# Turning float32 rows of the layer norms on TensorE and splitting them into float16 parts after the turn

## What was changed

The float32 rows `xn` are turned directly: TensorE multiplies them as weights by the float32 identity (12 products of 128 columns for each norm, where there were 16 float16 transposes); the channels 128 to 191 are turned twice, once into each half of the partitions. ScalarE no longer casts the rows to float16; it copies the two turned float32 banks to `x_parts` as float16. VectorE then subtracts the high parts from the banks in PSUM and writes the low parts. GpSimd's subtraction and the tiles `xh`, `xl` and `ident16` are gone.

```diff
--- before.py
+++ after.py
@@ -79,10 +79,10 @@
 ACT_AT = dict(copy1=0, x_evac=2, conv_tanh=3, scale_x=(9, 10), xc_high=4, z_evac=5, norm_apply2=5, copy2=7, gate_tanh=8, scores=9,
               delta_evac=8, bc_high=7, bc_mid=8, cw_rows=11, lift_x=(11, 12), shift_x=(13, 14), xc_copy=21, residual=3, finish=23, relu=18, abs=19,
               exp=20, ln=20, norm_apply1=22)
-DVE_AT = dict(mixer_out=1, conv=3, conv_gate=4, stats2=4, xc_low=5, z_gate=6, route_groups=9,
+DVE_AT = dict(mixer_out=1, low1=1, low2=7, conv=3, conv_gate=4, stats2=4, xc_low=5, z_gate=6, route_groups=9,
               route_experts=9, bc_rest=7, route_weights=10, bc_parts=9, steps=22, embed_out=21, stats1=21,
               step_inputs=22)
-POOL_AT = dict(inv_std2=4, norm_low2=5, with_out_b=9, inv_std1=21, norm_low1=22)
+POOL_AT = dict(inv_std2=4, with_out_b=9, inv_std1=21)
 
 
 COLS = ["in_b_x", "in_b_z", "conv_w0", "conv_w1", "conv_w2", "conv_b", "delta_b", "D_param"]
...
@@ -214,7 +211,7 @@
         winv = G[1][:, 464:464 + TT]
         pf = ctx.enter_context(nc.psum_tensor("pf", [P, 4, 512], F32))
         F = [pf[:, i, :] for i in range(4)]
-        turned = [[bank.bitcast(F16) for bank in pair] for pair in (F[0:2], G)]
+        turned = [F[0:2], G]
         up = [G if k and k % 2 == 0 else F[0:2] for k in range(EX)]
         cv = pf[:, 0:2, :].rearrange("p a b -> p (a b)")[:, 0:PK]
         zh = pg[:].rearrange("p a b -> p (a b)")[:, 0:PK]
...
@@ -267,8 +263,7 @@
         s_pow2 = sem("pow2")
         s_rs1 = sem("rs1")
         s_xn1 = sem("xn1")
-        s_xh = [sem(f"xh{i}") for i in range(2)]
-        s_xl = [sem(f"xl{i}") for i in range(2)]
+        s_x_high = [sem(f"x_high{i}") for i in range(2)]
         s_tr1 = sem("tr1")
         s_xt = [sem(f"xt{i}") for i in range(2)]
         s_in_peak = sem("in_peak")
@@ -561,19 +556,18 @@
 
             def turn(c, i, before):
 
-                pe.wait_ge(s_xh[i], c + 1)
+                pe.wait_ge([s_xn1, s_xn2][i], c + 1)
                 for sem, value in before:
                     wait(pe, sem, value)
-                pe.wait_ge(s_ident16, 1)
-                for half, src, done in ((0, xh[i], s_xl[i]), (1, xl[i], None)):
+                pe.wait_ge(s_d_diag, 1)
+                main, rest = turned[i]
+                for tt in range(TT):
+                    cols_ = slice(tt * P, (tt + 1) * P)
+                    mm(main[:, cols_], xn[i][:, tt, 0:P], ident[:], start=True, stop=True)
+                for rows, _ in halves:
                     for tt in range(TT):
-                        cols_ = slice(half * CH + tt * P, half * CH + (tt + 1) * P)
-                        nc.tensor.transpose(turned[i][0][:, cols_], src[:, tt, 0:P], ident16[:])
-                    for tt in range(TT):
-                        last = nc.tensor.transpose(turned[i][1][half * DR:(half + 1) * DR, tt * P:(tt + 1) * P],
-                                                   src[:, tt, P:D], ident16[:])
-                    if done is not None:
-                        pe.wait_ge(done, c + 1)
+                        cols_ = slice(tt * P, (tt + 1) * P)
+                        last = mm(rest[rows, cols_], xn[i][:, tt, P:D], ident[:], start=True, stop=True)
                 last.then_inc([s_tr1, s_tr2][i], 1)
 
             def embed(c, half, post):
@@ -913,21 +907,18 @@
             def norm_apply(c, i, src):
 
                 act.wait_ge([s_rs1, s_rs2][i], c + 1)
-                wait(act, s_xl[i], c)
+                wait(act, [s_tr1, s_tr2][i], c)
                 for tt in range(TT):
                     last = f(xn[i][:, tt, :], src[:, tt, :], ACT.Identity, bias=shift[i][:, tt:tt + 1],
                              scale=rstd[i][:, tt:tt + 1])
                 last.then_inc([s_xn1, s_xn2][i], 1)
 
-                act.wait_ge([s_xn1, s_xn2][i], c + 1)
-                f(xh[i][:].rearrange("p t d -> p (t d)"), xn[i][:].rearrange("p t d -> p (t d)"), ACT.Copy)\
-                    .then_inc(s_xh[i], 1)
-
             def copy_turned(c, i):
 
                 act.wait_ge([s_tr1, s_tr2][i], c + 1)
-                f(x_parts[i][:, 0:2, :], turned[i][0].rearrange("p (a b) -> p a b", a=2), ACT.Copy)
-                f(x_parts[i][:, 2, :], turned[i][1][:, 0:CH], ACT.Copy).then_inc(s_xt[i], 1)
+                for part, src in ((0, turned[i][0]), (2, turned[i][1])):
+                    last = f(x_parts[i][:, part, :], src, ACT.Copy)
+                last.then_inc(s_x_high[i], 1)
 
             def x_evac(c):
                 wait(act, s_cv2_ready, c * 2)
@@ -1221,6 +1212,14 @@
                     last = v.bn_aggr(mv[i][:, tt, :], stats[i][:, tt, :])
                 last.then_inc(mv_sem, 1)
 
+            def low_parts(c, i):
+
+                dve.wait_ge(s_x_high[i], c + 1)
+                main, rest = turned[i]
+                v.tensor_tensor(x_parts[i][:, 1, :], main, x_parts[i][:, 0, :], ALU.subtract)
+                v.tensor_tensor(x_parts[i][DR:P, 2, :], rest[DR:P, :], x_parts[i][DR:P, 2, :], ALU.subtract)\
+                    .then_inc(s_xt[i], 1)
+
             def conv(c):
 
                 for name, dst_l, src_l, done in (("conv_w0", slice(1, L), slice(0, L - 1), s_cv1_ready),
@@ -1377,6 +1376,8 @@
                 v.tensor_tensor(eg[k % 2] if k else eh[0], eq, lin, ALU.mult).then_inc(s_eg_ready, 1)
 
             def misc(slot, i, par, post, pre):
+                if pre and slot == DVE_AT["low1"]:
+                    low_parts(i + 1, 0)
                 if post and slot == DVE_AT["mixer_out"]:
                     mixer_out(i - 1, 1 - par)
                 if pre and slot == DVE_AT["conv"]:
@@ -1397,6 +1398,8 @@
                     route_weights(i - 1)
                 if pre and slot == DVE_AT["bc_rest"]:
                     split_bc(i + 1, 1 - par, 0)
+                if post and slot == DVE_AT["low2"]:
+                    low_parts(i - 1, 1)
                 if pre and slot == DVE_AT["bc_parts"]:
                     split_bc(i + 1, 1 - par, 1)
                 for k in range(EX):
@@ -1467,6 +1470,8 @@
                     dve.wait_ge(s_in_hi, i + 1)
                     v.tensor_tensor(in_lo[:, :, part], in_w[:, :, part], in_hi[:, :, part], ALU.subtract)\
                         .then_inc(s_in_ready, 1)
+                    if i == 0:
+                        low_parts(0, 0)
 
             def gate_bias():
 
@@ -1559,7 +1564,6 @@
             v.tensor_tensor(conv_bias[:], cols[:, ib:ib + 2], col_half[:, cw1:cw1 + 2], ALU.mult).then_inc(s_consts, 1)
             dve.wait_ge(s_consts, 2)
             v.tensor_tensor(conv_bias[:], conv_bias[:], col_half[:, cb:cb + 2], ALU.add)
-            v.tensor_copy(ident16[:], ident[:]).then_inc(s_ident16, 1)
             for part in range(2):
                 last = v.tensor_scalar(d_diag[:, part, :], ident[:], col(cols, "D_param", part), None, ALU.mult)
             last.then_inc(s_d_diag, 1)
@@ -1592,6 +1596,7 @@
             c = n_chunks - 1
             mixer_out(c, 1)
             norm_stats(c, 1, h1, s_h1_ready)
+            low_parts(c, 1)
             route_groups(c)
             route_experts(c)
             route_weights(c)
@@ -1616,12 +1621,6 @@
                 pool.wait_ge(pow_sem, c + 1)
                 pool.wait_ge(nm_sem, c + 1)
                 g.tensor_tensor(shift[i][:], neg_mean[i][:], rstd[i][:], ALU.mult).then_inc(rs_sem, 1)
-
-            def norm_low(c, i):
-
-                pool.wait_ge(s_xh[i], c + 1)
-                wait(pool, [s_tr1, s_tr2][i], c)
-                g.tensor_tensor(xl[i][:], xn[i][:], xh[i][:], ALU.subtract).then_inc(s_xl[i], 1)
 
             def with_out_b(c, par):
                 pool.wait_ge(s_h0_ready, c + 1)
@@ -1666,12 +1665,8 @@
             def misc(slot, i, par, post, pre):
                 if post and slot == POOL_AT["inv_std2"]:
                     inv_std(i - 1, 1)
-                if post and slot == POOL_AT["norm_low2"]:
-                    norm_low(i - 1, 1)
                 if pre and slot == POOL_AT["inv_std1"]:
                     inv_std(i + 2, 0)
-                if pre and slot == POOL_AT["norm_low1"]:
-                    norm_low(i + 2, 0)
                 for k in range(1, EX):
                     if post and slot == UP[k]:
                         expert_weigh(i - 1, k)
@@ -1683,7 +1678,6 @@
                         add_y(i, u)
                     if not post and u == LATE - 1:
                         inv_std(1, 0)
-                        norm_low(1, 0)
                     for slot in slots_of(u, post):
                         misc(slot, i, par, post, pre)
                     if u == POOL_AT["with_out_b"]:
@@ -1697,10 +1691,8 @@
                 g.tensor_tensor(w13_lo[i][:], w13_f32[i], w13_hi[i][:], ALU.subtract).then_inc(s_w13_ready, 1)
 
             inv_std(0, 0)
-            norm_low(0, 0)
             over_chunks(pool, lambda: body(0, 0, post=False), body, lambda: body(n_chunks - 1, 1, pre=False))
             inv_std(n_chunks - 1, 1)
-            norm_low(n_chunks - 1, 1)
```

(4 more changed lines are left out.)

## What the kernel has to compute

```
def _layernorm(x, eps=1e-05):
    m = mean(x, axis=-1); v = var(x, axis=-1)
    return (x - m) / sqrt(v + eps)

h = tok(x, W, b, alpha_w, alpha_a)            # 4096 tokens x 192
h = h + mixer(_layernorm(h))                  # in_proj, conv, silu, scan over 64 steps x 16 states, gate, out_proj
h = h + experts(_layernorm(h))                # sigmoid gate, 4 groups -> 2, 8 experts -> 2, silu(h1) * h3, plus a shared expert
```

## Where the time went without the edit

| | |
|---|---|
| time, median of 3 | 782.21 us |
| profiled execution, its own time | 781.55 us |
| its span | 779.8 us |
| busy: TensorE / VectorE / ScalarE / GpSimd | 599.2 / 614.5 / 485.2 / 584.7 us |
| mean granted clock of TensorE | 0.864 |
| chain that ended last: TensorE / issue / GpSimd / VectorE / ScalarE | 38 / 20 / 17 / 13 / 8 % |

### Its profile

How to read it: one execution, slowest core, us unless ns; L and a number is a source line. 1 busy time by engine, 2 the same in 40 slices (tenths; PEclk the granted TensorE clock), 3 DMA queues, 4 the chain that set the end, 5 groups by cost and what they waited for, 6 DMA issues and landing times.

```text
span 779.8 us, 11209 instructions
## 1 busy us (share of the span) xinstructions
PE 599.2 (77%) x3082; PEld 340.5 (44%) x3082; DVE 614.5 (79%) x986; ACT 485.2 (62%) x736; POOL 584.7 (75%) x499
## 2 busy tenths in 40 slices
PE   2443354878987799679977998689978985998497
PEld 2212112434653366326642564246533653465255
DVE  6878277889888997989898988898988888894142
ACT  3376589677577857777678765875777574341321
POOL 0105698788988899689969897889788988996122
PEclk9655555888999999989997999999987996799699
DMA  8323313324623362336432444234223322430021
GB/s 333 131 79 117 96 49 117 131 85 138 217 66 105 115 219 82 102 91 228 122 102 89 160 155 139 71 123 126 101 88 137 135 83 100 137 130 25 0 83 47
DMA packets 43041, 90.68 MB, mean 116 GB/s; under 512 B 5584, under 2 KB 28496, under 8 KB 41840
## 3 DMA queue, kind: packets, MB, share of 16 engines
q1 hardware_dynamic: 42992, 90.18, 34.4%
HBM read 85.57 MB, written 3.54 MB: 114 GB/s over the span
## 4 chain that ended last, share of the span: by engine, by line
PE 38%; issue 20%; POOL 17%; DVE 13%; ACT 8%; DMA 2%; SPq 1%; POOLq 1%; DVEq 0%; ACTq 0%
PE pf L552 9%; POOL hc L1645 9%; PE pg L552 7%; PE pf L795 6%; POOL work L1664 4%; PE pf L633 3%; PE pf L713 2%; PE pg L681 2%; POOL ya L1653 2%; PE pb L668 2%; PE pf L728 2%; DVE pb L1292 2%; DMA cg<-c_home 1%; ACT xn L918 1%; PE pf L726 1%
## 5 line engine op out<-in xcount | busy, mean ns | idle before, releaser
L1300 DVE TENSOR_TENSOR_SCAN hs<-decay,pb 128x512 f32<-128x512 f32 x192 | 234.4, 1221 | 43.2 <-ACT decay L1024 10.8
L1645 POOL TENSOR_TENSOR hc<-hs,cg 128x512 f32<-128x512 f32 x168 | 219.0, 1304 | 41.9 <-DVE hs L1300 34.5
L1653 POOL TENSOR_TENSOR ya<-ya,hc 128x512 f32<-128x512 f32 x144 | 183.5, 1275 | 11.3
L795 PE MATMUL pf<-w,work 128*128 128x192 f32 x576 | 107.7, 331 | 5.2 <-POOL work L1664 5.1
L1664 POOL TENSOR_TENSOR work<-work,cwg 128x512 f32<-128x512 f32 x64 | 81.4, 1273 | 32.1 <-DMA cwg<-cw_home 18.5
L1292 DVE TENSOR_TENSOR pb<-pb,ut 128x512 f32<-128x512 f32 x128 | 87.8, 686 | 20.1 <-PE pb L668 16.1
L795 PEld LDWEIGHTS pf<-w,work 128*128 128x128 f32 x576 | 96.6, 191 | 15.9 <-POOL work L1664 8.4
L1021 ACT ACTIVATE decay<-dt,a_neg 128x504 f32<-128x504 f32 x128 | 89.9, 705 | 5.0 <-DVE hs L1300 3.3
L552 PE MATMUL pf<-x_parts,w_hi 128*128 128x512 f16 x240 | 75.7, 430 | 8.8 <-DVE work L1377 5.1
L668 PE MATMUL pb<-bc,sel 96*128 96x512 bf16 x128 | 55.3, 433 | 30.3 <-DVE hs L1300 26.9
L1061 ACT ACTIVATE work<-pf,half_unscale 128x512 f32<-128x512 f32 x40 | 27.5, 687 | 69.7 <-PE pf L552 69.4
(11 more groups left out here) (216 smaller groups left out, 1168.3 us busy)
## 6 DMA issues: line engine op xcount, KB each, us to landing
cg<-c_home SPq DMA_DIRECT2D x64, 512.0 KB, 3.6
cg<-c_home SPq DMA_DIRECT2D x128, 128.0 KB, 3.8
cwg<-cw_home SPq DMA_DIRECT2D x32, 512.0 KB, 3.9
xs<-in_x_dram SPq DMA_DIRECT2D x7, 1536.0 KB, 7.4
out_dram<-h SPq DMA_DIRECT2D x8, 384.0 KB, 2.9
work<-in_w_dram SPq DMA_DIRECT2D x2, 1152.0 KB, 11.1
xs<-in_x_dram SPq DMA_DIRECT2D x2, 768.0 KB, 5.8
w<-in_w_dram SPq DMA_DIRECT2D x1, 864.0 KB, 13.9
```

The source lines that it names most:

```text
L795: last = mm(tok_tile(2, tt), eh[k % EH_RING][:, tt * P:(tt + 1) * P], w2[:, e, :], start=False, stop=(k == EX - 1), skip_group_check=True)
L1300: v.tensor_tensor_scan(hs[u % H_RING], decay[u % A_RING], b[:], 0.0, ALU.mult, ALU.add).then_inc(s_h_ready, 1)
L1645: g.tensor_tensor(dst, hs[u % H_RING], cg[slot][:, j, :], ALU.mult).then_inc(s_hc_ready, 1)
L1653: g.tensor_tensor(ya[:, j, :], ya[:, j, :], hc[j], ALU.add).then_inc(s_y_added, 1)
```

## Expected

The prediction took a chain of waits over all engines, about 82 us per chunk, as the bound. Seven chunks at 3.2 us (22 us), plus 3 and 2.5 us, were summed as +27 us: 808 us, 8 in 10 between 789 and 823.

## Timing with the edit

The edit cost 5.0% of the run time.

The kernel takes 820.75 us (median of 4, 819.2 to 824.37) where it took 782.12 us (median of 4): 38.6 us more, a ratio of 1.050 (95% interval 1.0461 to 1.0538). The profiled execution took 819.2 us, with a span of 817.4 us.

A forecast was written before the change was run, and what follows sets the result against it.

The forecast's parts named there:

- The direction and the mechanism: Slower, chance 0.87: longer turn, copies and subtractions lie on the chain, while most of GpSimd's saving does not reach the end.
- The second turn costs 2.4 us more per chunk: Second turn to the gate's products: 5.4 us of turning, copies and subtractions where 3.0 us passed before.
- The scan stands still behind VectorE's wait: At the second turn, VectorE's scans stand still behind its wait; no separate size was given.
- The first turn costs 0 to 1.4 us more, say 0.8: Before the mixer's projection: turn ends 0.6 us later, subtractions add 1.3 us, dropping ScalarE's 0.84 us cast gives part back.
- Seven chunks at 3.2 us, 22 us: Both turns' added cost per chunk, 3.2 us, over seven chunks: 22 us.
- The first norm costs 3 us, the last 2.5: First and last norms stand alone with TensorE at a low clock, doubling the longer turn: 3 and 2.5 us more.
- GpSimd's relief hardly reaches the end: GpSimd loses a 1.64 us subtraction per norm and its wait, 27.9 and 19.4 us; most does not reach the end.

## Looking back

### Why the loss came, and where the forecast fell short

The forecast was 808 us, slower with a chance of 0.87; the time is 820.75 us, slower by 38.6 us, inside the range of 789 to 823. The direction and the mechanism held; the sum, 27 us more, was too small by 30%, and the time lies near the upper end of the range. (Its terms, 7 x 3.2, 3 and 2.5 us, add up to 27.9, which gives 810 us and not 808.)

The main cause of the loss is the pair of subtractions on VectorE behind ScalarE's copies: with them alone left out the kernel took 792.4 us, 28.3 us less. They cost twice. First, they lengthen the way from a norm to its products by 1.4 us. Second, VectorE takes its work in order, so the scan stands still until the copies have landed (1.9 us of idle time ahead of the second pair of a chunk, 34.0 us ahead of all 16 pairs). With only the second norm's pair moved behind one more unit of the scan the kernel took 815.6 us, 5.1 us less, with the gate's products no later after the turn; 1.6 us of that are one turn that ran at a higher granted clock. The Trainium skill, page "PSUM — Partial Sum Buffer", section "Engine vs sequencer instructions", calls the queues of ScalarE, VectorE and GpSimd "strict FIFO"; the trace agrees, with 1.89 us of idle time ahead of the subtraction while the next unit of the scan stood behind it, and none once the unit stood in front. How the 28.3 us divide between these two and the 22 us of added work on VectorE, which was busy for 72.2 of 81.9 us of a chunk before, is not shown: in no run does VectorE do the work with nothing waiting for it.

Without the subtractions 10 us stay, which hold the longer turn: with 8 of its 12 products made as transposes, a turn 0.56 us shorter at the full clock, the kernel took 811.4 us, 9.3 us less. That run also took a stop of TensorE away (below), so the 9.3 us are not the price of the turn's length alone.

Point by point:

- *The second turn costs 2.4 us more per chunk (turn 2.6, copies twice 0.69, subtractions twice 0.69).* Right: 2.27 us, as 2.7 + 1.1 + 1.4 us of turn, copies and subtractions. The two copies took 1.08 us together, less than assumed.
- *The scan stands still behind VectorE's wait.* This was said and given no price: the step that failed. It is worth 1.16 us a chunk from the gate's products to the routing, because the routing is VectorE's own and comes behind the delayed units of the scan.
- *The first turn costs 0 to 1.4 us more, say 0.8.* Too low: 1.33 us from turn to projection in the mean. In three of the five chunks it cost 1.24 to 1.26 us, near the upper end of what was forecast. In the other two, where the program's loop over two chunks starts again, it cost 2.2 and 0.7 us, and the way to the turn grew as well. VectorE stops there, with nothing that the profile shows, for 2.00 and 1.95 us before and for 2.21 and 2.07 us after; after the change TensorE stops there too:

```profile
325.25 0.39 PE L662 MATMUL pb<-bc,sel 96*128 96x512 bf16 x1 [1.71 <-issue]
...
502.47 0.39 PE L662 MATMUL pb<-bc,sel 96*128 96x512 bf16 x1 [1.68 <-issue]
```

From the scan's step inputs (`ut`) to the projection these two chunks went from 8.0 and 9.3 us to 12.2 and 10.5, the other three from 8.5, 7.3 and 7.3 to 8.5, 8.4 and 8.5. In the longer of the two the turn behind the stop ran at a granted clock of 0.60, between the two levels of 1.2 and 2.4 GHz, and took 4.3 us. From the table of stretches (us; span of the stretch, then busy us and instructions of TensorE, its weight loads, VectorE, ScalarE, GpSimd; granted clock, DMA share, GB/s), with a turn of another chunk at the full clock under it:

```profile
321.50:325.20 3.70, 1.98 (x4) 0.68 (x4) 1.54 (x2) 2.63 (x6) 1.27 (x2) 1.00 0.17 54
325.60:329.90 4.30, 4.30 (x26) 3.81 (x26) 3.51 (x4) 0.01 (x1) 0.00 (x0) 0.60 0.71 203
...
502.80:505.40 2.60, 2.60 (x26) 2.31 (x25) 2.39 (x4) 0.00 (x0) 0.00 (x0) 1.00 0.92 250
```

- *Seven chunks at 3.2 us, 22 us.* Five full chunks cost 5.86 us each. Of the 2.66 us of difference 1.16 is VectorE's stop, 0.53 the first turn, and 1.1 are small delays elsewhere (0.68 from the experts' weights to the next `ut`, 0.21 in each of two other stretches), which no run took apart; the second turn was 0.13 cheaper than forecast.
- *The first norm costs 3 us, the last 2.5.* 2.7 and 1.5: at the end ScalarE's cast (0.84 us), gone from the chain, had not been taken off.
- *GpSimd's relief hardly reaches the end.* Right: in the kernel before, leaving its subtraction out gave 4.3 us of 25.7. After the change its idle time ahead of the products by C went from 41.9 to 91.1 us.

TensorE's stop goes with the number of its instructions. It is there, 1.6 to 2.3 us at both places, in all three kernels whose turn has 24 instructions (after, without the subtractions, with the second pair one slot later), and in none of the three whose turn has 16 (before, before without GpSimd's subtraction, after with the transposes). In the traces of the first three a transfer of 16 KB, of the kind "instruction", on the DMA queue q8 starts 2.5 to 3.1 us ahead of each stop's end; in the other three q8 has none there. The queue in the stretches 322 to 326 and 499 to 503 us after (packets, MB, share of 16 engines):

```profile
q8 instruction: 1, 0.02, 1.4%
...
q8 instruction: 1, 0.02, 1.6%
```

That TensorE waits for this transfer is not shown.

Open is why the clock fell in one of the two chunks where the loop starts again and not in the other (at 502.8 it was 1.00), and how the 10 us that stay without the subtractions divide between the longer turn and these stops; none of it was tried.

### What to carry to other kernels

Moving work from an engine with slack to one in the middle of a chain is priced by the latency it adds between producer and consumer, plus what stands behind it in the new engine's order until its input lands: read what the engine would do next and whether that is on the chain too. If the move is wanted, put the operation into the engine's order where its input has already landed; here one slot later gave 5 us in all. Instructions that overlap are not priced by their number: four transposes in place of half of an overlapping group gained nothing. Busy time that an engine loses is worth nothing until a chain that ends on it has been shown; leaving the work out of the old kernel measures that in one run.

### What the runs showed of the hardware

A float32 product by the identity of 128 columns went out as two instructions, and twelve of them took 2.6 us at a granted clock of 1.00 (502.80 to 505.40) and 4.9 us at 0.50 (692.30 to 697.20, the second norm of the last chunk but one). A float32 transpose of a 128 x 128 tile is one instruction and took 0.12 us against 0.27 for the pair, four in a row. With 64 columns of weights four transposes took 0.53 us and made the turn no shorter than the products they replaced: the products into partitions 0 to 63 and 64 to 127 had overlapped, with starts 0.05 us apart in place of 0.11, and sixteen of their instructions had needed 1.31 us from the first start to the last. VectorE's subtraction of 512 columns from PSUM took 0.69 us on 64 partitions as on 128.
